# Fifty-two weight tiles cast to HBM one token block later, in an attention and feed-forward kernel on eight cores

## The chip, the cores and the metric

The kernel runs on all eight cores of one Trainium2 chip. Every core does the same work on its own 2048 of the 16384 tokens, and the cores do not talk to each other. The time is that of the slowest core, in microseconds of the device. A profile shows one execution on the slowest core (here core 4).

## The reference, cut to what matters

```
x = x + layernorm(attention(layernorm(x)))          # x: 4 x 4096 x 2048
x = x + layernorm(ffn(layernorm(x)))

attention: per token, 32 channels of width 64. q, k, v = x[c] @ Wqkv[c] + bqkv[c];
           softmax over the channels e of q[c,d] * k[e,d] / 8, separately for every d;
           context with v; out = context @ Wout + bout
ffn:       gate = x @ w_gate.T; up = x @ w_up.T     # 8192 x 2048 each
           silu(gate) * up @ w_down.T               # 2048 x 8192
```

Attention never mixes tokens. The weights of the feed-forward part are float32 in HBM, 192 MB, and the kernel computes with them in bfloat16.

## The kernel before, in words

**Tiles.** The feed-forward weights are cut into 192 tiles of 128 x 2048 (i = 0 to 191): 128 gate and up tiles in turn, then 64 down tiles. The tokens of a core are cut into four *token blocks* of 512 (w = 0 to 3 in the code, block 0 to 3 here). Every block goes through all 192 tiles, so tile n = 192 w + i. One tile is 16 matmuls of 128x128 by 128x512 (L430 for gate and up, L451 for down), and each tile stands in one of five ring buffers `w_sb` (RING). The semaphore `ffn_mm` counts tiles that TensorE has finished.

**Slots.** Attention works on 64 tokens at a time in 8 steps, 256 steps in all. One step of attention is one *slot* g. All engines run the same list of slots, each with its share of the step and of the tiles that stand in the slot. From slot G0 = 71 on, slots also hold tiles: block w has slots 71 + 64 w and the 63 behind it (m = 0 to 63). `first_group(m)` says which tile a slot m starts with: 128 gate and up tiles over 39 slots, three or four a slot, then 64 down tiles over 25 slots. Before slot 71 there is attention only. Block 3 lies behind the last step of attention. A slot starts on TensorE with `context`, which waits for VectorE's weighted sum (L807). The gate and up products of a slot go through four PSUM buffers `fps`; ScalarE makes the sigmoid, VectorE two products per pair of tiles (L814, L825), which free the buffers.

**The last LayerNorm.** The output of block w - 1 gets its LayerNorm and residual on VectorE in slots 2 to 6 of block w, in eight pieces of three instructions (`finish`, L902 to L907; `FINISH_IN` says which slot has which piece). SP stores it from slots 4 to 7 on, and reads the 2 MB of the residual at the block's start.

**How the weights come.** A DMA issued by POOL can cast float32 to bfloat16. There are two ways. A *cast* (L323) copies a tile from the float32 weights to the bfloat16 buffer `wc` in HBM; it counts on one of four semaphores, so at most four are in flight. Later SP loads the tile from `wc` into the ring (L348). A *direct* tile is read by POOL from the float32 weights straight into the ring (L318), once its buffer is free. The kernel before casts tiles 0 to 126 ahead of block 0 (`PRECAST = 127`); tiles 127 to 191 of block 0 are direct, and the first 25 of them are stored from the ring to `wc` by SP (L355); the other 40 are direct and stored again in block 1 (`UNSTORED = 40`). Block 2 and 3 load everything from `wc`.

**What sets the order.** POOL's queue holds the loads of x (64 tokens, for attention), the casts and the direct loads, in the order of `pool_order`: each gets a number, a slot or part of one, and the list is sorted. POOL works it off in order, so an entry that waits holds up all behind it. An x load waits until the LayerNorm five pieces before it has been done (`xn2_done`, L861) and its buffer has been written out. SP's queue is in the order of the slots, two slots ahead.

Of the kernel before, what the change touches and what calls it, by code (L numbers as in the profile page):

```python
# [20 lines left out]
NW = TOK // W  # L21
# [23 lines left out]
G1 = G0 - 1  # L45
G2 = (G1 + 3) // 4 * 4

FINISH_IN = {2: (0,), 3: (1, 2), 4: (3, 4), 5: (5, 6), 6: (7,)}

PRECAST = 127  # L50
UNSTORED = 40


def window_slot(g):
# [5 lines left out]

def first_group(m):

    if m <= GU_SLOTS:
        return m * GU // GU_SLOTS
    return GU + (m - GU_SLOTS) * (GRP - GU) // (WSLOTS - GU_SLOTS)


def groups_of(g):
# [58 lines left out]

def direct(w, i):

    return i >= PRECAST if w == 0 else w == 1 and i >= GRP - UNSTORED  # L130


def stored(w, i):
    return direct(w, i) and (w == 1 or i < GRP - UNSTORED)


def casts_into(n):
# [9 lines left out]
    return f"w_in{b}", 16 * (n // RING + 1 - casts_into(n))  # L147


def store_count(n):  # L150

    return sum(stored(*divmod(t, GRP)) for t in range(n % RING, n, RING))


def pool_order():

    order = []
    for s in range(XR, NS):
        order.append((8 * s - 22, "x", s))
    for n in range(PRECAST):  # L160
        order.append((n / 1.1 - 10 if n < 90 else G0 + 2 + (n - 90) / 1.6, "cast", n))
    for g in range(G0, G0 + 2 * WSLOTS):
        for _, w, i in groups_of(g):
            if direct(w, i):
                order.append((g - 1, "direct", GRP * w + i))
    casts = max(t for t, kind, _ in order if kind == "cast")
    loads = min(t for t, kind, _ in order if kind == "direct")
    assert casts <= loads, (casts, loads)
    return [(kind, n) for _, kind, n in sorted(order)]


def build_program():
# [99 lines left out]
    for i in range(RING):  # L272
        sem[f"w_in{i}"] = nc.alloc_semaphore(f"w_in{i}")
        sem[f"w_cast{i}"] = nc.alloc_semaphore(f"w_cast{i}")
        sem[f"w_out{i}"] = nc.alloc_semaphore(f"w_out{i}")
    for i in range(CAST_SEMS):
        sem[f"cast{i}"] = nc.alloc_semaphore(f"cast{i}")

# [12 lines left out]
    with nc.Block() as block:  # L291
        @block.gpsimd
        def _(p):
            def load_x(s):
                b = s % XR
                if s >= XR:
                    p.wait_ge(sem[f"x2_out{b}"], 16 * (s // XR))
                    p.wait_ge(sem["xn2_done"], s - XR + 1)
                p.dma_start(out=xs[:, b, :, :], in_=xH[s * 128:(s + 1) * 128, :]
                            ).then_inc(sem[f"x_in{b}"], 16)  # L300

            load_x(0)
            p.dma_start(out=wqkv_sb.ap(), in_=wqkv_d).then_inc(sem["wqkv_in"], 16)
            p.dma_start(out=wout_sb.ap(), in_=wout_d).then_inc(sem["wout_in"], 16)
            p.dma_start(out=ident_sb.ap(), in_=ident_d).then_inc(sem["ident_in"], 16)
            p.dma_start(out=ind_sb.ap(), in_=ind_d).then_inc(sem["ind_in"], 16)
            for s in range(1, XR):
                load_x(s)
            for kind, n in pool_order():
                if kind == "x":  # L310
                    load_x(n)
                    continue
                if kind == "direct":
                    b = n % RING
                    p.wait_ge(sem["ffn_mm"], n - RING + 1)
                    if store_count(n):
                        p.wait_ge(sem[f"w_out{b}"], 16 * store_count(n))
                    p.dma_start(out=w_sb[b].ap(), in_=w_source(n % GRP)).then_inc(sem[f"w_cast{b}"], 16)  # L318
                    continue
                b = n % CAST_SEMS  # L320
                if n >= CAST_SEMS:
                    p.wait_ge(sem[f"cast{b}"], 16 * (n // CAST_SEMS))
                p.dma_start(out=wc[n * 128:(n + 1) * 128, :], in_=w_source(n)  # L323
                            ).then_inc(sem[f"cast{b}"], 16)
            for b in range(CAST_SEMS):
                p.wait_ge(sem[f"cast{b}"], 16 * len(range(b, PRECAST, CAST_SEMS)))
            for b in range(XR):
                p.wait_ge(sem[f"x_in{b}"], 16 * len(range(b, NS, XR)))
            for b in range(RING):
                last = GRP * NW - 1 - (GRP * NW - 1 - b) % RING  # L330
                p.wait_ge(sem[f"w_cast{b}"], 16 * casts_into(last))

        @block.sync
        def _(s):
            def load_w(n):
                b = n % RING
                w, i = divmod(n, GRP)
                if n >= RING:
                    s.wait_ge(sem["ffn_mm"], n - RING + 1)
                if store_count(n):  # L340
                    s.wait_ge(sem[f"w_out{b}"], 16 * store_count(n))
                if w == 0:
                    s.wait_ge(sem[f"cast{i % CAST_SEMS}"], 16 * (i // CAST_SEMS + 1))
                elif w == 1 and stored(0, i):
                    s.wait_ge(sem[f"w_out{i % RING}"], 16 * (store_count(i) + 1))
                elif w == 2 and stored(1, i):
                    s.wait_ge(sem[f"w_out{(GRP + i) % RING}"], 16 * (store_count(GRP + i) + 1))
                s.dma_start(out=w_sb[b].ap(), in_=wc[i * 128:(i + 1) * 128, :]  # L348
                            ).then_inc(sem[f"w_in{b}"], 16)

# [679 lines left out]
```

## Time and profile before

| | us |
|---|---|
| three runs | 3659.53, 3662.63, 4154.52 |
| median | 3662.63 |
| the profiled execution | 3658.62 |
| its span on core 4 (other cores 3643.3 to 3655.5) | 3657.1 |
| TensorE busy in it | 3338.5 |
| VectorE busy | 2533.2 |
| ScalarE busy | 1900.3 |

The span is the time from the first to the last instruction on a core, and the profiled execution's own time is a little longer. "Busy" is time with an instruction in the engine; waiting does not count. A row with "<-" names what ended a wait. The third run is far above the other two.

### The profile page before, as it was taken

The page shows a single profiled execution, that of the slowest core. Times are in us where ns is not written, and L with a number is a line of the kernel's source. Part 1 is how long each engine was busy: PE and PEld are TensorE (multiplying, and loading weights), DVE is VectorE, ACT ScalarE, POOL GpSimd, SP SyncE. Part 2 cuts the span into 40 slices and gives each one's busy share as a digit, 9 for nine tenths or more (in the row PEclk, how much of TensorE's full clock was granted, in tenths as well). Part 3 has the DMA queues.
Part 4 walks back from the last instruction along what each step waited for, and adds up shares of the span by engine and source line. Part 5 has one row for each costly group of instructions (what it writes and reads, how often), then busy time and mean ns, then how long its engine had stood idle before and what let it go on. Part 6 is the DMA issues. An engine that isn't in the chain of part 4 may idle for free.

```text
span 3657.1 us, 57112 instructions; the slowest of 8 cores (3643.3 to 3657.1 us)
## 1 busy us (share of the span) xinstructions
PE 3338.5 (91%) x19492; PEld 1588.4 (43%) x19800; DVE 2533.2 (69%) x2870; ACT 1900.3 (52%) x2298; POOL 140.9 (4%) x272
## 2 busy tenths in 40 slices
PE   5777778889998998999999998999999999999996
PEld 4555533334443443444444433444444444444442
DVE  6888867668887789888888779888888532221002
ACT  6888845456664555666665554666655322222100
POOL 1111100000001100000000100000000000000000
PEclk9898889999999999999999999999999999999998
DMA  9999998884479874444446994444443465445444
GB/s 116 114 115 116 114 161 167 166 167 139 139 171 208 138 158 147 146 136 139 141 134 158 218 241 147 145 140 139 136 136 124 141 190 182 155 150 155 149 146 138
DMA packets 161036, 550.74 MB, mean 151 GB/s; under 512 B 17208, under 2 KB 17232, under 8 KB 160624
## 3 DMA queue, kind: packets, MB, share of 16 engines
q1 hardware_dynamic: 122256, 415.37, 36.8%
q0 software_dynamic: 38496, 131.70, 27.9%
q8 instruction: 164, 2.69, 0.3%
q14 instruction: 120, 0.98, 0.1%
HBM read 619.40 MB, written 125.83 MB: 204 GB/s over the span
## 4 chain that ended last, share of the span: by engine, by line
PE 62%; DMA 27%; DVE 5%; issue 3%; ACT 1%; POOL 0%; DVEq 0%; SPq 0%; ACTq 0%; POOLq 0%
PE fps L430 41%; PE fps L451 15%; DMA wc<-wgH 13%; DMA w_sb<-wc 6%; DMA w_sb<-wdH 4%; DMA wc<-w_sb 4%; PE cps L495 2%; DVE es_sb L803 2%; PE sps L549 1%; PE qps L526 1%; ACT es_sb L711 1%; DVE zs_sb L784 1%; DVE zs_sb L781 1%; PE qps L538 1%; PE qps L532 1%
## 5 line engine op out<-in xcount | busy, mean ns | idle before, releaser
L430 PE MATMUL fps<-xn_sb,w_sb 128*128 128x512 bf16 x7989 | 1817.1, 383 | 71.0 <-DMA w_sb<-wc 57.0
L430 PEld LDWEIGHTS fps<-xn_sb,w_sb 128*128 128x128 bf16 x8192 | 788.5, 99 | 1044.6 <-issue 148.9
L451 PE MATMUL fps<-gated_sb,w_sb 128*128 128x512 bf16 x3992 | 909.5, 381 | 31.0 <-DMA w_sb<-wdH 23.5
L711 ACT ACTIVATE es_sb<-es_sb 128x4096 bf16<-128x4096 bf16 x238 | 858.0, 3605 | 0.5 <-DVE es_sb L773 0.4
L451 PEld LDWEIGHTS fps<-gated_sb,w_sb 128*128 128x128 bf16 x4096 | 391.6, 98 | 513.6 <-issue 66.1
L773 DVE TENSOR_TENSOR es_sb<-q_sb,kd_sb 128x4096 bf16<-128x4096 bf16 x238 | 543.6, 2285 | 45.7 <-PE cps L495 41.6
L803 DVE TENSOR_TENSOR es_sb<-es_sb,u_sb 128x4096 bf16<-128x4096 bf16 x238 | 545.5, 2292 | 25.5 <-DVE u_sb L799 0.9
L590 ACT ACTIVATE e_sb<-fps 128x512 f32<-128x512 f32 x256 | 152.3, 595 | 759.0 <-PE fps L430 758.6
L814 DVE TENSOR_TENSOR m_sb<-m_sb,fps 128x512 bf16<-128x512 bf16 x256 | 175.1, 684 | 426.7 <-ACT m_sb L604 426.6
L784 DVE TENSOR_TENSOR zs_sb<-zs_sb 128x1024 bf16<-128x1024 bf16 x558 | 262.1, 470 | 58.7 <-DVE zs_sb L781 0.5
L495 PE MATMUL cps<-es_sb,wout_sb 128*64 128x512 bf16 x1164 | 184.6, 414 | 116.7 <-DVE es_sb L803 85.8
L611 ACT ACTIVATE xn_sb<-fps 128x512 bf16<-128x512 f32 x64 | 38.0, 594 | 398.6 <-PE fps L451 398.6
L807 DVE TENSOR_TENSOR es_sb<-es_sb 128x2048 bf16<-128x2048 bf16 x185 | 226.6, 1225 | 19.2
L781 DVE TENSOR_TENSOR zs_sb<-es_sb 128x2048 bf16<-128x2048 bf16 x185 | 225.2, 1218 | 0.0
L825 DVE TENSOR_TENSOR gated_sb<-m_sb,fps 128x512 bf16<-128x512 bf16 x256 | 175.5, 686 | 38.5 <-PE fps L430 35.1
L604 ACT ACTIVATE m_sb<-e_sb 128x512 bf16<-128x512 f32 x256 | 161.2, 630 | 39.7 <-ACT e_sb L590 3.0
L590 ACT ACTIVATE e_sb<-e_sb 128x512 f32<-128x512 f32 x256 | 161.4, 630 | 24.1 <-ACT e_sb L590 0.7
L590 ACT ACTIVATE rz_sb<-zf_sb 128x128 bf16<-128x128 bf16 x186 | 56.1, 302 | 222.8 <-DVE zf_sb L788 222.8
L890 DVE TENSOR_TENSOR gated_sb<-mean_sb 128x512 f32<-128x512 f32 x4 | 2.7, 686 | 229.4 <-ACT mean_sb L629 229.4
L549 PE MATMUL sps<-xs_sb,ones_sb 128*128 128x128 bf16 x1536 | 111.1, 230 | 47.0 <-ACT xs_sb L669 46.7
L495 PEld LDWEIGHTS cps<-es_sb,wout_sb 128*64 128x64 bf16 x1164 | 51.7, 113 | 215.8 <-issue 207.7
L799 DVE TENSOR_TENSOR u_sb<-v_sb,rz_sb 128x128 bf16<-128x128 bf16 x256 | 56.4, 220 | 111.2 <-ACT rz_sb L706 110.8
(72 smaller groups left out, 1909.3 us busy)
## 6 DMA issues: line engine op xcount, KB each, us to landing
w_sb<-wc SPq DMA_DIRECT2D x663, 512.0 KB, 3.6
w_sb<-wdH POOLq DMA_DIRECT2D x104, 512.0 KB, 11.2
wc<-w_sb SPq DMA_DIRECT2D x65, 512.0 KB, 11.2
wc<-wgH POOLq DMA_DIRECT2D x64, 512.0 KB, 20.3
wc<-wuH POOLq DMA_DIRECT2D x63, 512.0 KB, 20.3
yT<-gated_sb SPq DMA_DIRECT2D x16, 1024.0 KB, 7.0
xs_sb<-xH POOLq DMA_DIRECT2D x32, 256.0 KB, 8.2
x2w<-xs_sb SPq DMA_DIRECT2D x32, 256.0 KB, 4.8
```

What stands on the lines that cost most here:

```text
L430: mm = t.matmul(out=fps[(i + 2) % 4].ap(), lhsT=w_sb[n % RING].ap()[:, ft * 128:(ft + 1) * 128], rhs=xn2_sb[w % 2].ap()[:, ft * W:(ft + 1) ...
L451: mm = t.matmul(out=fps[2 + dt % 2].ap(), lhsT=w_sb[n % RING].ap()[:, sh * 128:(sh + 1) * 128], rhs=gated[:, h * W:(h + 1) * W], start=(h ...
L495: mm = t.matmul(out=jt(cps[b].ap()[64 * par:64 * par + 64, :]), lhsT=wout_sb.ap()[:, 64 * par:64 * par + 64], rhs=es4(g)[:, j, 16 * b + pa ...
L590: a.activation(**kw).then_inc(sem["act_chain"], 1)
L711: a.activation(out=es, in_=es, func=AF.Exp, scale=0.125).then_inc(sem["exp_done"], 1)
L773: v.tensor_tensor(out=es4(g), in0=q.unsqueeze(2).broadcast_to([128, 2, 32, TS]), in1=kd.unsqueeze(1).broadcast_to([128, 2, 32, TS]), op=AL ...
L781: link(v.tensor_add(out=zs, in0=es[:, :, 0:16, :], in1=es[:, :, 16:32, :]))
L784: link(v.tensor_add(out=zs[:, :, 0:n, :], in0=zs[:, :, 0:n, :], in1=zs[:, :, n:2 * n, :]))
L803: v.tensor_tensor(out=es, in0=es, in1=u, op=ALU.mult).then_inc(sem["p_done"], 1)
L807: v.tensor_add(out=es[:, 0, :, :], in0=es[:, 0, :, :], in1=es[:, 1, :, :]).then_inc(sem["pre_done"], 1)
L814: v.tensor_mul(out=m, in0=m, in1=fps[(i + 2) % 4].ap()).then_inc(sem["t1_done"], 1)
L825: v.tensor_mul(out=gated[:, h * W:(h + 1) * W], in0=m_sb[n % 2].ap(), in1=fps[(i + 2) % 4].ap()).then_inc(sem["gated_done"], 1)
```

## The change

Tiles 127 to 139 are also cast ahead (`PRECAST = 140`), so in block 0 tiles 140 to 191 are direct, 52 of them. Nothing is stored from the ring any more. The 52 tiles are cast to `wc` by POOL during block 1, each once `ffn_mm` has reached `paced(n)`: from tile 194 on, five casts for every twelve tiles, the last at 316. Blocks 1, 2 and 3 load all tiles from `wc`. In `pool_order` the numbers of x loads and casts change. `first_group` gives slots 2 to 6 of every block 22 gate and up tiles, where they had 16, and the other 34 slots the remaining 106.

```diff
+FINISH_TILES = 22
-PRECAST = 127
-UNSTORED = 40
+PRECAST = 140
+LEAD = 88
...
-    if m <= GU_SLOTS:
-        return m * GU // GU_SLOTS
-    return GU + (m - GU_SLOTS) * (GRP - GU) // (WSLOTS - GU_SLOTS)
+    if m > GU_SLOTS:
+        return GU + (m - GU_SLOTS) * (GRP - GU) // (WSLOTS - GU_SLOTS)
+    heavy = sum(q in FINISH_IN for q in range(m))
+    share = GU - FINISH_TILES
+    plain = GU_SLOTS - len(FINISH_IN)
+    return heavy * FINISH_TILES // len(FINISH_IN) + (m - heavy) * share // plain
...
-    return i >= PRECAST if w == 0 else w == 1 and i >= GRP - UNSTORED
+    return w == 0 and i >= PRECAST
+def paced(n):
+    if n < PRECAST:
+        return 12 * (n - LEAD) // 5
+    return GRP + 2 + 12 * (n - PRECAST) // 5
...
+def slot_of(n):
+    w, i = divmod(n, GRP)
+    return G0 + WSLOTS * w + max(m for m in range(WSLOTS) if first_group(m) <= i)
...
     for s in range(XR, NS):
-        order.append((8 * s - 22, "x", s))
-    for n in range(PRECAST):
-        order.append((n / 1.1 - 10 if n < 90 else G0 + 2 + (n - 90) / 1.6, "cast", n))
-    for g in range(G0, G0 + 2 * WSLOTS):
-        for _, w, i in groups_of(g):
-            if direct(w, i):
-                order.append((g - 1, "direct", GRP * w + i))
...
+        order.append((8 * s - 20, "x", s))
+    for n in range(GRP):
+        order.append(((n / 1.1 - 7 if n <= LEAD else G0 + (n - LEAD) / 1.9) if n < PRECAST else slot_of(paced(n)), "cast", n))
+    for i in range(PRECAST, GRP):
+        order.append((slot_of(i - RING) + 0.5, "direct", i))
...
                     p.wait_ge(sem["ffn_mm"], n - RING + 1)
-                    if store_count(n):
-                        p.wait_ge(sem[f"w_out{b}"], 16 * store_count(n))
...
                 b = n % CAST_SEMS
+                if n >= PRECAST:
+                    p.wait_ge(sem["ffn_mm"], paced(n))
                 if n >= CAST_SEMS:
...
-                if w == 0:
+                if w == (0 if i < PRECAST else 1):
                     s.wait_ge(sem[f"cast{i % CAST_SEMS}"], 16 * (i // CAST_SEMS + 1))
-                elif w == 1 and stored(0, i):
-                    s.wait_ge(sem[f"w_out{i % RING}"], 16 * (store_count(i) + 1))
...
-            def store_w(n):
-                b = n % RING
-                i = n % GRP
-                s.wait_ge(sem[f"w_cast{b}"], 16 * casts_into(n))
-                s.dma_start(out=wc[i * 128:(i + 1) * 128, :], in_=w_sb[b].ap()
-                            ).then_inc(sem[f"w_out{b}"], 16)
...
-                    if n >= 3 and stored(*divmod(n - 3, GRP)):
-                        store_w(n - 3)
```

POOL's queue from the end of the casts ahead to the last x loads, in the kernel before (x loads read `xH`; `w_sb<-wdH` is a direct tile):

```order
L299 DMA xs_sb<-xH 128x1024 x2
L318 DMA w_sb<-wuH 128x2048
L318 DMA w_sb<-wdH 128x2048 x15
L299 DMA xs_sb<-xH 128x1024
L318 DMA w_sb<-wdH 128x2048 x20
L299 DMA xs_sb<-xH 128x1024
L318 DMA w_sb<-wdH 128x2048 x21
L299 DMA xs_sb<-xH 128x1024
L318 DMA w_sb<-wdH 128x2048 x8
L299 DMA xs_sb<-xH 128x1024 x6
L318 DMA w_sb<-wdH 128x2048 x11
```

Six x loads (20 to 25) stand together between the direct tiles of block 0 and those of block 1. The same place in the changed kernel, a little further on (`wc<-wdH` is a cast of a down tile):

```order
L317 DMA w_sb<-wdH 128x2048 x21
L300 DMA xs_sb<-xH 128x1024
L317 DMA w_sb<-wdH 128x2048 x3
L324 DMA wc<-wdH 128x2048 x9
L300 DMA xs_sb<-xH 128x1024
L324 DMA wc<-wdH 128x2048 x11
L300 DMA xs_sb<-xH 128x1024
L324 DMA wc<-wdH 128x2048 x11
L300 DMA xs_sb<-xH 128x1024
L324 DMA wc<-wdH 128x2048 x10
L300 DMA xs_sb<-xH 128x1024
L324 DMA wc<-wdH 128x2048 x10
```

The x loads 20 to 24 now stand one by one among the casts of block 1, and each casting entry waits for a count of finished tiles. Further up in the queue, x load 12 stood behind cast 91 and stands behind cast 97; load 13 behind 104, now 112; load 14 behind 117, now 127; load 15 behind 126, now 139.

SP's queue at the tail of block 1 in the kernel before (`wc<-w_sb` is the store of a direct tile, `x2w<-xs_sb` the spill of 64 tokens for the residual):

```order
L348 DMA w_sb<-wc 128x2048
L355 DMA wc<-w_sb 128x2048 x16
L360 DMA x2w<-xs_sb 128x1024
L355 DMA wc<-w_sb 128x2048 x21
L360 DMA x2w<-xs_sb 128x1024
L348 DMA w_sb<-wc 128x2048
```

And in the changed kernel:

```order
L343 DMA w_sb<-wc 128x2048 x21
L348 DMA x2w<-xs_sb 128x1024
L343 DMA w_sb<-wc 128x2048 x20
L348 DMA x2w<-xs_sb 128x1024
L343 DMA w_sb<-wc 128x2048 x21
```

The stores are gone, and loads stand in their place.

TensorE in slots 139 and 140, which are slots 4 and 5 of block 1, in the kernel before (`cps` is the context, `qps` the projections of the next 64 tokens; 16 matmuls into `fps` are one tile):

```order
L495 MATMUL cps<-es_sb,wout_sb 64x512 x4
L430 MATMUL fps<-xn_sb,w_sb 128x512 x16
L526 MATMUL qps<-ind_sb,brow_sb 128x512
L532 MATMUL qps<-xn_sb,wqkv_sb 128x64 x8
L430 MATMUL fps<-xn_sb,w_sb 128x512 x32
L495 MATMUL cps<-es_sb,wout_sb 64x512 x4
L430 MATMUL fps<-xn_sb,w_sb 128x512 x16
L526 MATMUL qps<-ind_sb,brow_sb 128x512
L538 MATMUL qps<-xn_sb,wqkv_sb 128x64 x8
L430 MATMUL fps<-xn_sb,w_sb 128x512 x32
```

And in the changed kernel:

```order
L480 MATMUL cps<-es_sb,wout_sb 64x512 x4
L415 MATMUL fps<-xn_sb,w_sb 128x512 x16
L511 MATMUL qps<-ind_sb,brow_sb 128x512
L517 MATMUL qps<-xn_sb,wqkv_sb 128x64 x8
L415 MATMUL fps<-xn_sb,w_sb 128x512 x64
L480 MATMUL cps<-es_sb,wout_sb 64x512 x4
L415 MATMUL fps<-xn_sb,w_sb 128x512 x16
L511 MATMUL qps<-ind_sb,brow_sb 128x512
L523 MATMUL qps<-xn_sb,wqkv_sb 128x64 x8
L415 MATMUL fps<-xn_sb,w_sb 128x512 x48
```

Slot 4 has five tiles where it had three, slot 5 four where it had three. Slots 2 to 7 hold 4, 4, 5, 4, 5 and 3 tiles; before they held 3, 4, 3, 3, 3 and 4.

## Rows read from the trace of the kernel before

**Rows 1.** The page's first part, TensorE and the others: busy us, share, instructions.
```profile
PE 3338.5 (91%) x19492; PEld 1588.4 (43%) x19800; DVE 2533.2 (69%) x2870; ACT 1900.3 (52%) x2298; POOL 140.9 (4%) x272
```

**Rows 2.** DMA view of 100 to 470 us: issues, KB each, median us to landing.
```profile
wc<-wuH POOLq DMA_DIRECT2D x36, 512.0 KB, 19.9
```

**Rows 3.** DMA view of 490 to 570 us: queues (packets, MB, share), issues.
```profile
q0 software_dynamic: 1838, 6.47, 65.0%
q1 hardware_dynamic: 1842, 6.70, 34.8%
...
w_sb<-wc SPq DMA_DIRECT2D x13, 512.0 KB, 27.1
wc<-wgH POOLq DMA_DIRECT2D x6, 512.0 KB, 25.1
wc<-wuH POOLq DMA_DIRECT2D x5, 512.0 KB, 24.7
```

**Rows 4.** Waits of 480 to 830 us: us in total, times, longest.
```profile
PE fps L430 <- DMA w_sb<-wc: 55.5, 32, 3.3
```

**Rows 5.** Stretches: length, busy PE, PEld, DVE, ACT, POOL, clock, DMA share, GB/s.
```profile
480.20:826.60 346.40, 289.18 (x1462) 124.91 (x1491) 231.80 (x276) 169.67 (x213) 18.61 (x36) 0.94 0.87 166
2272.60:2548.50 275.90, 272.95 (x1479) 123.02 (x1507) 242.07 (x292) 169.60 (x215) 1.58 (x3) 1.00 0.47 141
```

**Rows 6.** Timeline of POOL from 555 us: start, us, instruction, idle before.
```profile
559.92 0.52 POOL L323 DMA_DIRECT2D wc<-wgH  x1 [6.30 <-DMA wc<-wgH]
614.84 0.55 POOL L299 DMA_DIRECT2D xs_sb<-xH  x1 [54.41 <-DVE xn_sb L861]
```

**Rows 7.** Stretches: slots 110 to 120, 174 to 184, 121 to 134, 185 to 198.
```profile
1064.50:1196.50 132.00, 120.73 (x639) 52.43 (x653) 102.75 (x114) 63.50 (x71) 15.31 (x29) 0.96 1.02 206
1877.90:1996.90 119.00, 116.13 (x639) 51.56 (x653) 102.61 (x115) 63.56 (x71) 4.76 (x10) 1.00 0.57 143
1196.50:1350.60 154.10, 151.69 (x859) 68.67 (x874) 132.05 (x148) 85.01 (x96) 18.46 (x35) 1.00 0.78 136
1996.90:2167.90 171.00, 156.31 (x857) 69.14 (x872) 132.12 (x148) 85.18 (x96) 18.47 (x35) 0.98 1.02 220
```

**Rows 8.** DMA view of 1990 to 2160 us, direct tiles with stores.
```profile
w_sb<-wdH POOLq DMA_DIRECT2D x33, 512.0 KB, 12.4
wc<-w_sb SPq DMA_DIRECT2D x33, 512.0 KB, 11.3
```

**Rows 9.** DMA view of 1225 to 1340 us, direct tiles without stores.
```profile
w_sb<-wdH POOLq DMA_DIRECT2D x25, 512.0 KB, 6.3
```

**Rows 10.** Waits of 1950 to 2170 us.
```profile
POOL w_sb L318 <- DMA wc<-w_sb: 129.4, 29, 9.1
```

**Rows 11.** Stretches: slots 2 to 7 and 8 to 13 of block 1, 2 to 7 of block 2.
```profile
1374.50:1471.50 97.00, 85.49 (x438) 37.82 (x448) 89.41 (x110) 50.56 (x65) 0.53 (x1) 0.93 0.50 153
1471.50:1548.20 76.70, 74.91 (x407) 33.66 (x414) 65.76 (x79) 48.02 (x61) 0.00 (x0) 1.00 0.46 138
2193.50:2288.70 95.20, 82.71 (x438) 36.83 (x446) 87.92 (x107) 48.70 (x65) 0.53 (x1) 0.95 0.51 153
```

**Rows 12.** Timeline of TensorE in slots 140 and 141, slots 5 and 6 of block 1.
```profile
1416.38 0.62 PE L495 MATMUL cps<-es_sb,wout_sb 128*64 128x512 bf16 x4 [1.87 <-DVE es_sb L807]
...
1422.74 7.07 PE L430 MATMUL fps<-xn_sb,w_sb 128*128 128x512 bf16 x32
1435.86 1.06 PE L495 MATMUL cps<-es_sb,wout_sb 128*64 128x512 bf16 x4 [6.05 <-DVE es_sb L807]
```

**Rows 13.** Timeline of VectorE in slot 140: the product that finishes an up tile.
```profile
1428.97 0.69 DVE L825 TENSOR_TENSOR gated_sb<-m_sb,fps 128x512 bf16<-128x512 bf16 x1
```

**Rows 14.** DMA view of 1600 to 1880 us, the body of block 1.
```profile
q1 hardware_dynamic: 10620, 37.93, 43.2%
...
w_sb<-wc SPq DMA_DIRECT2D x70, 512.0 KB, 3.4
```

**Rows 15.** The x loads (L299) over the whole span.
```profile
DMA to landing us min/median/max: 3.8/8.2/27.5
```

More of the change, by code:

```diff
@@ L35 @@
 GU_SLOTS = 39
+FINISH_TILES = 22
+FINISH_IN = {2: (0,), 3: (1, 2), 4: (3, 4), 5: (5, 6), 6: (7,)}
 FIRST = -2 * STEPS
@@ L46 @@
 G2 = (G1 + 3) // 4 * 4
-FINISH_IN = {2: (0,), 3: (1, 2), 4: (3, 4), 5: (5, 6), 6: (7,)}
-PRECAST = 127
-UNSTORED = 40
+PRECAST = 140
+LEAD = 88
 def window_slot(g):
@@ L128, in direct @@
 def direct(w, i):
-    return i >= PRECAST if w == 0 else w == 1 and i >= GRP - UNSTORED
-def stored(w, i):
-    return direct(w, i) and (w == 1 or i < GRP - UNSTORED)
+    return w == 0 and i >= PRECAST
[6 more added lines that the diff above has]
+    return G0 + WSLOTS * w + max(m for m in range(WSLOTS) if first_group(m) <= i)
 def casts_into(n):
@@ L147, in arrival @@
     return f"w_in{b}", 16 * (n // RING + 1 - casts_into(n))
-def store_count(n):
-    return sum(stored(*divmod(t, GRP)) for t in range(n % RING, n, RING))
 def pool_order():
@@ L158, in pool_order @@
     for s in range(XR, NS):
-        order.append((8 * s - 22, "x", s))
-    for n in range(PRECAST):
-        order.append((n / 1.1 - 10 if n < 90 else G0 + 2 + (n - 90) / 1.6, "cast", n))
-    for g in range(G0, G0 + 2 * WSLOTS):
-        for _, w, i in groups_of(g):
-            if direct(w, i):
-                order.append((g - 1, "direct", GRP * w + i))
-    casts = max(t for t, kind, _ in order if kind == "cast")
-    loads = min(t for t, kind, _ in order if kind == "direct")
-    assert casts <= loads, (casts, loads)
+        order.append((8 * s - 20, "x", s))
[3 more added lines that the diff above has]
+        order.append((slot_of(i - RING) + 0.5, "direct", i))
     return [(kind, n) for _, kind, n in sorted(order)]
@@ L274, in build_program @@
         sem[f"w_cast{i}"] = nc.alloc_semaphore(f"w_cast{i}")
-        sem[f"w_out{i}"] = nc.alloc_semaphore(f"w_out{i}")
     for i in range(CAST_SEMS):
@@ L325, in _ @@
             for b in range(CAST_SEMS):
-                p.wait_ge(sem[f"cast{b}"], 16 * len(range(b, PRECAST, CAST_SEMS)))
+                p.wait_ge(sem[f"cast{b}"], 16 * len(range(b, GRP, CAST_SEMS)))
             for b in range(XR):
@@ L339, in load_w @@
                     s.wait_ge(sem["ffn_mm"], n - RING + 1)
-                if store_count(n):
-                    s.wait_ge(sem[f"w_out{b}"], 16 * store_count(n))
-                if w == 0:
+                if w == (0 if i < PRECAST else 1):
                     s.wait_ge(sem[f"cast{i % CAST_SEMS}"], 16 * (i // CAST_SEMS + 1))
-                elif w == 1 and stored(0, i):
-                    s.wait_ge(sem[f"w_out{i % RING}"], 16 * (store_count(i) + 1))
-                elif w == 2 and stored(1, i):
-                    s.wait_ge(sem[f"w_out{(GRP + i) % RING}"], 16 * (store_count(GRP + i) + 1))
                 s.dma_start(out=w_sb[b].ap(), in_=wc[i * 128:(i + 1) * 128, :]
                             ).then_inc(sem[f"w_in{b}"], 16)
-            def store_w(n):
-                b = n % RING
-                i = n % GRP
-                s.wait_ge(sem[f"w_cast{b}"], 16 * casts_into(n))
-                s.dma_start(out=wc[i * 128:(i + 1) * 128, :], in_=w_sb[b].ap()
-                            ).then_inc(sem[f"w_out{b}"], 16)
             def spill(c):
@@ L405, in _ @@
                 s.wait_ge(sem[f"w_in{b}"], 16 * (last // RING + 1 - casts_into(last)))
-                s.wait_ge(sem[f"w_out{b}"], 16 * store_count(GRP * NW + (b - GRP * NW) % RING))
             for b in range(XR):
```

## The prediction

> **What bounds the kernel now.** I read the page's busy shares first, then a table of stretches, then the DMA view of single stretches, then the waits. TensorE is busy for 91% of the span [rows 1], so a change can win only where TensorE idles or runs at the lower clock, and loses where it adds such places. Each of the four token blocks works through 192 weight tiles, and a tile beside attention takes 275.9 / 69 = 4.0 us where nothing disturbs it: that is slots 7 to 27 of block 2, 69 tiles, in the second row of [rows 5], with TensorE busy 272.95 us at a clock of 1.00. Four places differ from that:
>
> - *Front of block 0.* Casts run beside the tile loads. Alone, casts take all the DMA: twice 36 in 370 us, 5.14 us each (one half stands in [rows 2]). Beside loads, 80 us held 13 loads and 11 casts [rows 3]: one tile per 6.2 us instead of 4.0, or (80 - 13 x 4.0) / 11 = 2.5 us lost per cast. TensorE's waits name the loads [rows 4]. The whole stretch (slots 71 to 91, 68 tiles) took 346.4 us, the first row of [rows 5], where 68 x 4.0 = 272 would do: 74 us lost. POOL issued 36 DMAs in it (x36 in that row), two of them x loads, and about three casts were in flight from before: 37 casts, 2.0 us each. It is less than 2.5 because x loads stop the cast queue in between (54.4 us once, [rows 6]), and the five-deep ring fills again.
> - *Tail of block 0.* Slots 110 to 120 hold tiles that are loaded directly and stored back; 132.0 us against 119.0 for the same slots of block 1, which load from wc: the first two rows of [rows 7].
> - *Tail of block 1.* Slots 185 to 198 hold direct tiles with stores: 171.0 us against 154.1 for the same slots of block 0, direct but without stores: the last two rows of [rows 7]. A direct load lands 12.4 us after its issue and the store takes 11.3 more [rows 8], and the next load waits for the store [rows 10]; with both, a buffer of the five is held too long. Without stores a direct load lands in 6.3 us [rows 9].
> - *The slots with the last LayerNorm* (slots 2 to 7 of blocks 1 and 2). 97.0 and 95.2 us for 20 tiles; the next six slots of block 1 need 76.7 for 19 [rows 11], so 80.2 with one more. TensorE waits there for VectorE's weighted sum, 1.87 and 6.05 us in front of two contexts [rows 12], idles 11.5 and 12.5 us in all, and is granted 0.93 and 0.95 of its clock, so for part of the stretch 1.2 instead of 2.4 GHz.
>
> **The change, term by term.**
>
> *13 casts more in front (127 to 139).* They run beside the tile loads of block 0 like the 37 before them, at 2.0 (mean) to 2.5 us (marginal, since each refill of the ring is already spent): 26 to 33, I take **+30**. The x loads stand 6 to 10 casts later in the queue from load 12 on (load 13 behind cast 112, before it was 104), but wait for the same LayerNorms, so the queue still stops and the casts come in three bursts again. The x loads 5 to 11, before tile 0, come up to two casts earlier than before and can only land earlier: 0.
>
> *Tail of block 0.* The 25 stores go and 52 tiles instead of 65 are direct: what is lost is the difference of the two rows, **-13**; at least the time that TensorE idled there, 132.0 - 120.7 = 11, at most a little over the difference, 15.
>
> *Tail of block 1.* The 40 direct tiles and their stores become loads from wc: the difference of the rows, **-17**, between the idle time, 171.0 - 156.3 = 15, and 19, since the first two of the 40 tiles stand ahead of the stretch. On SP 65 store issues go and 53 loads come; on POOL 53 direct loads go and 65 casts come. SP no longer waits for stores to finish, nothing else on it moves.
>
> *52 casts in block 1.* They are let go one by one as tiles finish, 5 per 12 tiles, one every 9.6 us. What they want of the DMA queues: a cast 5.14 us [rows 2], 2.4 loads at 43.2% of 280 us / 70 = 1.7 us each [rows 14], together 9.3; or, by the shares beside each other [rows 3], 0.650 x 80 / 11 = 4.7 and 0.348 x 80 / 13 = 2.1 per load, 9.8. So the body of the block is just about full, 97 to 102%. In front of it 4 MB of output and 2 MB of residual come on top while the ring is 16 us (four tiles) ahead. At 97% the loss is near 0; at 102% it is 0.2 x 51 = 10, and for the front up to 20 more. I take **+12**, nearer the lower end, because a cast is let go only by finished tiles: if tiles are late, so are casts, and no burst of four queues as in block 0. Range 0 to 30.
>
> The Trainium skill ("DMA: Bandwidth & Descriptors", Queues, rings and completion order) says that each DMA engine takes turns between the queues with work, a packet at a time. The trace agrees for block 0: 13 loads to 11 casts. By that rule alone the new casts would hold up loads as in block 0, paced or not, and the term would be +130; that is the slow rival below. Against it, the Trainium skill ("HBM Reference", Specifications (TRN2)) gives about 358 GB/s to a core: 2.8 MB per cast period would by estimate take 7.9 us of 9.6, and the term would be 0. No run here shows that limit.
>
> *More tiles beside the last LayerNorm.* Slots 2 to 7 of a block hold 25 tiles instead of 20. Elsewhere five tiles cost 5 x 3.5 = 17.5 us (32 matmuls, two tiles, took 7.07, [rows 12]). Here they fill the gaps; but one of them falls into slot 2, where there is none (3.5), and each costs VectorE 0.69 us [rows 13], 3.4 in all, on an engine without pause there; I let 2 of it show. Gain 17.5 - 3.5 - 2 = 12 per block, for blocks 1 and 2 **-24**. Upper end: all of the excess goes, 97.0 - 80.2 = 16.8 and 15.0, -32. Lower end: slots with five tiles run into the four PSUM buffers, which VectorE frees only after its LayerNorm pieces; then 4 each, -8. In block 3 there is no attention, and in block 0 the front is set by the loads: 0.
>
> Sum: 30 - 13 - 17 + 12 - 24 = -12. The profiled execution took 3658.6 us, so 3646.6; it was 4.0 below the median, so about **3650**.
>
> **Rivals.**
>
> 1. *Block 1 turns into a second block 0* (slower). If the loads take turns with every cast, 52 x 2.5 = 130 in place of 12: 3768. For it: 97 to 102% leaves no room, and rows 3 show 1:1. Against: in block 0 four casts were always in flight; here a cast's wait on finished tiles keeps it to one or two. It decides from the point where a cast and 2.4 loads need more than 9.6 us together. Chance 0.08.
> 2. *The x loads come late behind paced casts* (slower). Load 21 stands behind cast 159, which waits for tile 46 of block 1, in slot 14; its squares stand in slot 17 (152 in all): 2.5 slots of 12.8 us, 32 us. Landing takes 8.2 us, 27.5 at most [rows 15]. If it took 45, the five loads among the casts would cost 13 each, 65: 3715. Chance 0.03.
> 3. *The extra casts of block 0 fall where the DMA rests* (faster). Its share over the front is 0.87, not 1 [rows 5]. Then the 30 is 0: 3620. Against: the rests are where the cast queue stands behind an x load, and the casts stand behind it too. Chance 0.12.
> 4. Of the four things that the change is said to do, "first casts unpaced" does nothing: the casts of block 0 wait for no tile before or after. It has no term.
>
> **Numbers.** The forecast has 0.77. Its own bounds: 26 - 15 - 19 + 0 - 32 = -40 and 33 - 11 - 15 + 30 - 8 = +29. With rival 3 and part of the worse costs in block 1 the range is 3615 to 3700. A difference of 2%, 73 us, is about what a measurement of this kernel tells from no change. Faster by more needs under 3589, more than all gains with no cost: 0.02. Slower by more needs above 3736, rival 1 alone: 0.08. Within: 0.90.
>
> **What would show it.** Right: the stretch of 68 tiles at the front of block 0 takes some 375 us; the direct tiles of block 0 and all of block 1's tail run at 4.0 to 4.2 us; block 1 shows a DMA share near 1 with a few us of waits for loads; slots 2 to 7 of blocks 1 and 2 take about 102 us for 25 tiles at a clock nearer 1. Wrong: waits for loads all through block 1's gate and up tiles, ScalarE waiting for x, or five-tile slots that wait for VectorE's products.

## The result and the profile after

The changed kernel takes 0.9967 of the time before, with an interval of 0.9953 to 0.998. That is a gain of some 12 us, well inside the 2% that count as no change. The medians of all eight runs each are 3653.34 and 3664.97 us; the forecast was about 3650. The profiled execution took 3647.53 us with a span of 3646.0 on core 3; before it was 3658.62 and 3657.1 on core 4. So 11 us went, where the sum said 12. Some executions of most kernels here have one die at a clearly lower clock and take longer, mostly some 4000 us; the ratios with their intervals and the tables below leave them out.

The page of the changed kernel: busy time of the engines (us, share of the span, instructions), the costliest group of TensorE with its idle time and what ended it, and all the ways in which tiles now move.

```profile
PE 3362.5 (92%) x19800; PEld 1593.8 (44%) x19800; DVE 2532.8 (69%) x2870; ACT 1900.6 (52%) x2298; POOL 146.8 (4%) x284
...
L415 PE MATMUL fps<-xn_sb,w_sb 128*128 128x512 bf16 x8192 | 1842.2, 384 | 86.7 <-DMA w_sb<-wc 77.4
```

TensorE's share is 92% where [rows 1] had 91%. Of the 86.7 us that it idled in front of gate and up tiles, 77.4 ended with a load from `wc`. The next view says where. These are stretches of the changed kernel on core 3 (length, busy PE, PEld, DVE, ACT, POOL, clock, DMA share, GB/s). In order: the first 68 tiles (slots 71 to 90), the whole gate and up part of block 0 (slots 71 to 109), slots 110 to 120, slots 2 to 7 of block 1, slot 8 of block 1, the middle of block 1, slots 185 to 198, and slots 2 to 7 of block 2.

```profile
484.70:845.80 361.10, 296.22 (x1476) 125.65 (x1476) 225.09 (x268) 166.52 (x207) 27.36 (x53) 0.93 0.94 166
484.70:1092.70 608.00, 537.71 (x2796) 233.06 (x2797) 440.64 (x529) 319.01 (x399) 28.44 (x55) 0.96 0.77 159
1092.70:1212.10 119.40, 117.15 (x654) 51.56 (x653) 103.58 (x116) 63.63 (x71) 11.07 (x21) 1.00 0.65 125
1390.10:1499.70 109.60, 100.95 (x526) 44.82 (x526) 95.70 (x120) 52.92 (x71) 6.24 (x12) 0.97 0.86 199
1499.70:1517.30 17.60, 13.48 (x62) 5.55 (x63) 8.95 (x8) 9.10 (x11) 0.52 (x1) 0.90 0.78 229
1593.90:1879.00 285.10, 283.97 (x1564) 126.52 (x1563) 256.66 (x307) 187.64 (x233) 16.79 (x33) 1.00 0.85 189
2014.70:2168.70 154.00, 152.75 (x873) 68.52 (x872) 132.09 (x148) 84.92 (x96) 1.05 (x2) 1.00 0.44 129
2192.60:2295.90 103.30, 99.00 (x529) 44.53 (x528) 92.30 (x115) 53.15 (x71) 0.00 (x0) 0.98 0.56 171
```

The first row answers to the first of [rows 5], the third and the seventh to the first and the last of [rows 7], the fourth and the eighth to the first and the last of [rows 11]. The front of block 0 got longer at a clock of 0.93; the rows behind it, except those of slots 2 to 8 of block 1, are at a clock of 0.98 to 1.00 with TensorE nearly always busy. In the middle of block 1 TensorE idles 1.1 us of 285, with 29 casts beside the loads.

One core can be 3 us off in a stretch, so the terms below are worked out from medians over the eight cores of one execution each. The stretches are cut at the ends of the contexts that open the slots. All in us:

| slots | what is there | before | changed | difference |
|---|---|---|---|---|
| 71 to 109 | front of block 0, casts beside loads | 582.5 | 605.1 | +22.6 |
| 110 to 120 | direct tiles; before with stores | 129.2 | 119.4 | -9.8 |
| 137 to 142 | slots 2 to 7 of block 1; 20 tiles, now 25 | 96.0 | 104.8 | +8.8 |
| 143 to 148 | the next six slots | 77.3 | 83.7 | +6.4 |
| 149 to 173 | rest of gate and up, block 1 | 329.7 | 313.7 | -16.0 |
| 185 to 198 | tail of block 1; before direct, with stores | 171.6 | 154.1 | -17.5 |
| 199, 200 | before the last two direct tiles | 25.4 | 23.9 | -1.5 |
| 201 to 206 | slots 2 to 7 of block 2 | 95.8 | 103.2 | +7.4 |
| 207 to 237 | rest of gate and up, block 2 | 406.1 | 389.1 | -17.0 |

These sum to -16.6; all other stretches moved by less than 1 us. The median of the eight spans went from 3654.1 to 3641.1, by 13, and the slowest core by 11. The medians of the stretches need not add up to the median of the spans, so a term is good to 2 or 3 us.

Four views show how block 0 and block 1 lost what they lost. First the DMA view of 490 to 570 us (queues with packets, MB and share; issues with their number, size and median us to landing; q0 is POOL's queue, q1 that of SP) and TensorE's waits of 480 to 850 us (total, times, longest):

```profile
q0 software_dynamic: 1851, 6.51, 62.1%
q1 hardware_dynamic: 1974, 7.23, 37.8%
...
w_sb<-wc SPq DMA_DIRECT2D x16, 512.0 KB, 22.5
wc<-wgH POOLq DMA_DIRECT2D x7, 512.0 KB, 24.9
wc<-wuH POOLq DMA_DIRECT2D x6, 512.0 KB, 26.0
```
```profile
PE fps L415 <- DMA w_sb<-wc: 66.8, 35, 3.5
```

This is the picture of [rows 3] and [rows 4] again: casts and loads by turns (13 and 16 in 80 us), a load lands after 22.5 us, and TensorE gets a tile every 5 us instead of 4. The waits grew from 55.5 to 66.8 us.

Then TensorE's timeline at the one place of block 1 that got worse (start, us, instruction, idle before it), around the start of slot 8 (the context at 1499.03):

```profile
1487.02 3.61 PE L415 MATMUL fps<-xn_sb,w_sb 128*128 128x512 bf16 x16 [0.50 <-DMA w_sb<-wc]
1493.80 5.30 PE L415 MATMUL fps<-xn_sb,w_sb 128*128 128x512 bf16 x16 [3.17 <-DMA w_sb<-wc]
...
1503.82 5.30 PE L415 MATMUL fps<-xn_sb,w_sb 128*128 128x512 bf16 x16 [4.17 <-DMA w_sb<-wc]
...
1509.62 7.07 PE L415 MATMUL fps<-xn_sb,w_sb 128*128 128x512 bf16 x32
```

Three tiles wait for their loads, 7.8 us in all, and two of them then take 5.30 us instead of 3.6: TensorE idled, and the granted clock (0.67 over each of these two tiles, 0.90 over slot 8) was in part the lower one of 1.2 GHz. After that the loads are in time until the block's end. What else moved there, 1424 to 1518 us:

```profile
w_sb<-wc SPq DMA_DIRECT2D x20, 512.0 KB, 10.1
wc<-wdH POOLq DMA_DIRECT2D x8, 512.0 KB, 11.1
yT<-gated_sb SPq DMA_DIRECT2D x4, 1024.0 KB, 20.1
```

Loads, casts and the four 1 MB stores of block 0's output came together, and a load took 10.1 us to land.

### The profile page after: what moved, and what is told of

Read it like the earlier page. It is cut to its first block, busy times and chain, and to the rows that moved or that the text cites. A ratio compares the mean times of both kernels' runs of the same rounds, so it can differ in the third digit from the quotient of the medians.

```text
span 3646.0 us, 56831 instructions; the slowest of 8 cores (3630.1 to 3646.0 us)
## 1 busy us (share of the span) xinstructions
PE 3362.5 (92%) x19800; PEld 1593.8 (44%) x19800; DVE 2532.8 (69%) x2870; ACT 1900.6 (52%) x2298; POOL 146.8 (4%) x284
## 4 chain that ended last, share of the span: by engine, by line
PE 68%; DVE 11%; DMA 8%; issue 7%; ACT 5%; DVEq 0%; ACTq 0%; POOL 0%; SPq 0%; POOLq 0%
PE fps L415 39%; PE fps L436 18%; DMA w_sb<-wc 7%; DVE es_sb L788 4%; PE cps L480 3%; ACT es_sb L696 3%; PE sps L534 2%; PE qps L511 2%; DVE zs_sb L769 1%; DVE zs_sb L766 1%; PE fps L496 1%; PE qps L523 1%; DVE es_sb L758 1%; PE qps L517 1%; DVE es_sb L792 1%
## 5 line engine op out<-in xcount | busy, mean ns | idle before, releaser
L415 PE MATMUL fps<-xn_sb,w_sb 128*128 128x512 bf16 x8192 | 1842.2, 384 | 86.7 <-DMA w_sb<-wc 77.4
L792 DVE TENSOR_TENSOR es_sb<-es_sb 128x2048 bf16<-128x2048 bf16 x185 | 226.6, 1225 | 19.6 <-DVE es_sb L788 0.5
L534 PEld LDWEIGHTS sps<-xs_sb,ones_sb 128*128 128x128 bf16 x1536 | 103.4, 105 | 64.9 <-issue 48.6
```

What stands on the lines that cost most here:

```text
L415: mm = t.matmul(out=fps[(i + 2) % 4].ap(), lhsT=w_sb[n % RING].ap()[:, ft * 128:(ft + 1) * 128], rhs=xn2_sb[w % 2].ap()[:, ft * W:(ft + 1) ...
L534: mm = t.matmul(out=sps.ap()[:, 2 * TS * at:2 * TS * (at + 1)] .rearrange("p (a t) -> p a t", a=2), lhsT=ones_sb.ap(), rhs=xs[:, r:SQ + 1: ...
L792: v.tensor_add(out=es[:, 0, :, :], in0=es[:, 0, :, :], in1=es[:, 1, :, :]).then_inc(sem["pre_done"], 1)
```

## The experiments

Theory A holds that the front of block 0 loses because four casts are always in flight: they take every second turn from the loads, and what counts is how the casts are let go, not how many there are. Theory B holds that the DMA has no room for casts beside loads, however they are let go. Two smaller questions: what the fuller slots are worth by themselves, and what stalls block 1 around slot 143. All lengths are medians over the eight cores, as above; a length over several stretches is the sum of their medians. Each ratio is to the kernel before, run on the same chip. The runs stand on three chips, e1, e2, e3 and e6 on one, c1, e4, e5 and e7 on the second, c2, e8b, e9 and e10 on the third, and lengths are compared best on one of them: with the same front, slots 71 to 109 took 599.8 us in e6 and 607.5 in e10.

### Pace the casts of the front: e1_front_paced

```diff
-        order.append(((n / 1.1 - 7 if n <= LEAD else G0 + (n - LEAD) / 1.9) if n < PRECAST else slot_of(paced(n)), "cast", n))
+        order.append((n / 1.1 - 7 if n <= LEAD else slot_of(paced(n)), "cast", n))
...
-                if n >= PRECAST:
+                if n > LEAD:
```

> The changed kernel, but the casts 89 to 139 also wait for finished tiles, five casts per twelve tiles from tile 0 of block 0 on. Theory A (a cast costs 2.0 to 2.5 us when casts stand four deep in the queue, because then one load gets through per cast; one at a time it hides): the 51 casts lose at most 15 us instead of about 100, so the front of block 0 (68 tiles) takes 275 to 300 us instead of some 370, and the time falls by 70 to 95 to 3555 to 3580. Rival B (a cast costs what its bytes cost, in whatever order): 51 casts still fall into the same tiles, the time stays within 10 us of the changed kernel.

Measured: 0.976 of the kernel before (0.9737 to 0.9784), lowest run 3554.97. Slots 71 to 109 took 517.2 us instead of 605. The stretch and the DMA view of 490 to 570 us:

```profile
484.70:1000.60 515.90, 511.83 (x2796) 228.47 (x2797) 439.69 (x529) 318.76 (x399) 30.62 (x59) 0.99 0.81 190
```
```profile
q1 hardware_dynamic: 2729, 9.95, 47.8%
q0 software_dynamic: 1458, 5.32, 46.5%
...
w_sb<-wc SPq DMA_DIRECT2D x19, 512.0 KB, 10.1
wc<-wgH POOLq DMA_DIRECT2D x6, 512.0 KB, 12.3
wc<-wuH POOLq DMA_DIRECT2D x5, 512.0 KB, 12.9
```

The same casts are done in this stretch and cost almost nothing: 128 tiles at 4.0 are 512, and TensorE is busy 511.83 of 515.90 us. The DMA moved 15.35 MB in 80 us where the changed kernel moved 13.81 (the sums of the two queues and some small ones), and 19 loads went instead of 16. Theory A holds, B falls. Against the changed kernel's 0.9967, the ratio 0.976 is some 76 us, where the stretch shows 88: on this chip the unpaced front was shorter (599.8 and 597.5 in e6 and e2), and the pair that stands on one chip, c1 and e7 below, gives 605.0 and 516.6.

### Take the pace from block 1: e2_back_unpaced

```diff
-                if n >= PRECAST:
-                    p.wait_ge(sem["ffn_mm"], paced(n))
```

> The changed kernel without the wait of the 52 later casts for finished tiles; they are held up by the x loads between them only. Theory A: they stand four deep beside the loads and cost 2.0 to 2.5 us each like the casts in front, 80 to 115 us more than the changed kernel, 3730 to 3765, with TensorE waiting for loads at the end of block 0 and through block 1. Rival B: within 10 us of the changed kernel.

Measured: 1.0226 (1.0201 to 1.0251), 3725 us. Slots 135 and 136 took 71.9 us instead of 23.9, slots 137 to 173 together 535.6 instead of 502.2. Against a block without any stall (e6, below: 23.9 and 493.8) that is 90 us for 52 casts, 1.7 each on average. The DMA view of 1364 to 1437 us, from the first tiles of block 1 on, and TensorE's longest wait there:

```profile
q0 software_dynamic: 1849, 6.46, 69.1%
q1 hardware_dynamic: 1848, 5.01, 30.1%
...
wc<-wdH POOLq DMA_DIRECT2D x11, 512.0 KB, 24.4
w_sb<-wc SPq DMA_DIRECT2D x7, 512.0 KB, 57.4
gated_sb<-x2w SPq DMA_DIRECT2D x1, 2048.0 KB, 60.3
```
```profile
1431.09 5.24 PE L413 MATMUL fps<-xn_sb,w_sb 128*128 128x512 bf16 x16 [39.48 <-DMA w_sb<-wc]
```

Eleven casts against seven loads, and a load lands after 57 us. The wait of 39.48 us is for the first load that SP issues behind the 2 MB read of the residual; so casts and residual hold it up together, and 1.7 is a mean over the block, not what each cast cost. So rival 1 of the prediction is a real mechanism, but it needs the unpaced queue. Against the changed kernel the ratios differ by 2.6%, some 94 us, inside the 80 to 115 that were expected; the 3725 lie below the expected 3730 because this chip is faster with the kernel before too (3641 to 3646 us).

### The slots of the last LayerNorm as before: e3_even_slots

```diff
-    if m > GU_SLOTS:
-        return GU + (m - GU_SLOTS) * (GRP - GU) // (WSLOTS - GU_SLOTS)
-    heavy = sum(q in FINISH_IN for q in range(m))
...
+    if m <= GU_SLOTS:
+        return m * GU // GU_SLOTS
+    return GU + (m - GU_SLOTS) * (GRP - GU) // (WSLOTS - GU_SLOTS)
```

> The changed kernel with the gate and up tiles spread evenly over 39 slots as before. If the fuller slots beside the last LayerNorm are worth 11 to 12 us in each of blocks 1 and 2: 20 to 26 us more than the changed kernel, about 3674, with TensorE idle again 11 to 12 us in slots 2 to 7 of block 2. If block 2 became shorter for another reason (its loads, the missing stores): no difference.

Measured: 1.0018 (1.0006 to 1.0031). By the ratios that is some 19 us more than the changed kernel, just under the 20 to 26 expected. Block 2 loses 10, where 11 to 12 were expected: slots 201 to 237 take 502.3 us, against 492.3 in the changed kernel. Block 1 loses nothing, 503.4 against 502.2: the 9 us of the fuller slots go, but so does the stall, since slots 143 to 148 take 76.8 us (77.3 in the kernel before, also with 19 tiles) with the same casts and the same stores. The DMA view of 1424 to 1518 us shows faster loads and faster stores than the changed kernel had:

```profile
w_sb<-wc SPq DMA_DIRECT2D x20, 512.0 KB, 6.5
wc<-wdH POOLq DMA_DIRECT2D x8, 512.0 KB, 9.4
yT<-gated_sb SPq DMA_DIRECT2D x3, 1024.0 KB, 11.6
```

I had not foreseen that the fuller slots are one of the stall's conditions. The two blocks make 11 of the 19 us. The front, 607.3 us beside 599.8 and 597.5 in e6 and e2 on the same chip, may hold the rest; e4, with the fuller slots in the kernel before, shows no such gain in front (584.0 against 582.5), so this stays open.

### The fuller slots alone in the kernel before: e4_before_packed

The kernel before with `FINISH_TILES = 22` and the changed `first_group`, nothing else.

> The kernel before with the fuller slots beside the last LayerNorm alone (22 tiles in slots 2 to 6). If they are worth 11 to 12 us in each of blocks 1 and 2 when no casts run there: 20 to 24 us less than the kernel before, and both blocks show it. If the gain needs the missing stores: less than 10 us.

Measured: 0.9947 (0.9927 to 0.9966), about -19 us, just under the 20 to 24 expected. Slots 137 to 173 take 494.0 us instead of 503.0, slots 201 to 237 take 491.3 instead of 501.9: 9.0 and 10.6 us. The stretch of slots 137 to 142:

```profile
1372.60:1477.40 104.80, 99.13 (x519) 44.62 (x528) 92.70 (x115) 52.95 (x71) 0.00 (x0) 0.97 0.54 167
```

TensorE idles 5.7 us there, where it idled 11.5 [rows 11], and the clock rose from 0.93 to 0.97.

### Thirteen casts fewer in front: e5_precast127

```diff
-PRECAST = 140
+PRECAST = 127
```

This has 65 direct tiles in block 0, none stored, and 65 casts in block 1.

> The changed kernel with 127 tiles cast ahead as before, so 65 direct tiles in block 0 and 65 casts in block 1. If each cast more in front costs 2.0 to 2.5 us and a paced one in block 1 next to nothing: 26 to 33 us less than the changed kernel, shown by tile 127 of block 0 ending that much earlier. If the front's loss does not depend on the number of casts (the x loads set it): within 8 us of the changed kernel.

Measured: one run that counts, 3626.81 us, against 3648.58 for the changed kernel on the same chip, so -22, without an interval, where 26 to 33 were expected. Slots 71 to 109 took 583.3 us against 605.0: -21.7, or 1.7 per cast, with only the number of casts and what stands behind them in the queue changed. Slots 110 to 120 took 119.4 all the same, with as many direct tiles as before but none stored: it was the stores that made them longer before.

### Let the casts of block 1 start later: e6_back_later and e10_back_later_again

```diff
-    return GRP + 2 + 12 * (n - PRECAST) // 5
+    return GRP + 36 + 12 * (n - PRECAST) // 5
```

The first of the 52 casts now waits for tile 36 of block 1, 34 tiles later than before (the expectation names the 34 as the tile).

> The changed kernel with the 52 later casts starting at tile 34 of block 1 instead of tile 2, same spacing. If the one stall of block 1 (about 11 us at tiles 28 to 32) comes from casts beside the output of block 0 on the same DMA engines: it goes, 8 to 11 us less than the changed kernel, about 3643. If the casts cost their 11 us wherever they run: no difference.

Measured: 0.9965 (0.9949 to 0.998), by the ratio alone no better than the changed kernel on another chip. But slots 143 to 148 took 75.7 us instead of 83.7, so the stall is gone. The DMA view of 1424 to 1518 us:

```profile
w_sb<-wc SPq DMA_DIRECT2D x23, 512.0 KB, 4.8
yT<-gated_sb SPq DMA_DIRECT2D x4, 1024.0 KB, 7.3
wc<-wdH POOLq DMA_DIRECT2D x2, 512.0 KB, 6.1
```

To compare it with the changed kernel on one chip, both ran again.

> The changed kernel with the 52 later casts starting at tile 36 of block 1, once more. In the traces it loses 8 to 10 us less in slots 143 to 148; if that is all that differs, it is 7 to 11 us faster than the changed kernel on the same chip, 0.2 to 0.3%. The earlier run of it alone stood at the same ratio as the changed kernel on another chip; if that holds on one chip, the stall is given back elsewhere.

Measured: 0.9945 (0.9925 to 0.9964), runs of 3637.18 to 3644.48. The changed kernel beside it (c2 below) has its runs at 3648.38 and above: 11 us between the lowest of each, 12 between the medians. The stall is gone here too, 75.7.

### The changed kernel again: c1_changed and c2_changed_again

> The changed kernel itself again, beside the other kernels of this call, so that they are compared on one chip. Expected 0.995 to 0.998 of the kernel before, with block 1 losing about 10 us at its tiles 28 to 32 and slots 2 to 7 of block 2 taking some 103 us for 25 tiles.

Measured: one run that counts, 3648.58, without an interval; slots 71 to 109 took 605.0 and slots 143 to 148 took 85.8.

> The changed kernel once more, beside the later start of the next run on the same chip: 0.995 to 0.998 of the kernel before.

Measured: 0.9996 (0.9966 to 1.0025). Eight of the ten runs behind it lie at 3648.38 to 3657.65; the other two, 3678.22 and 3681.68, blur the ratio. Slots 71 to 109 took 607.6, slots 143 to 148 took 84.1. The stages are those of the first trace in both.

### Both mended: e7_both_paced_later

The edits of e1 and e6 together.

> The changed kernel with the casts 89 to 139 paced by tiles of block 0 and the 52 later casts starting at tile 36 of block 1. If the two effects add: 8 to 11 us less than with the front paced alone, so 85 to 105 us less than the changed kernel, about 3540 to 3550. If the later start is worth nothing in time (the earlier run of it alone was not clearly faster): the same as with the front paced alone, about 3555.

Measured: 0.9715 (0.9683 to 0.9747), median 3553.15, runs of 3548.29 to 3568.93, so faster than both kernels by some 100 us; against c1 on the same chip it is 95, inside the 85 to 105 expected. The front took 516.6, slots 143 to 148 took 75.7. TensorE's share and its costliest group in the page:

```profile
PE 3340.6 (94%) x19800; PEld 1592.8 (45%) x19800; DVE 2530.8 (71%) x2870; ACT 1899.8 (53%) x2298; POOL 146.8 (4%) x284
...
L415 PE MATMUL fps<-xn_sb,w_sb 128*128 128x512 bf16 x8192 | 1817.2, 381 | 15.6 <-DVE gated_sb L810 9.2
```

Of the 77.4 us of waiting for loads nothing is left that this row would name.

### One cast in flight, without a pace: e8b_one_in_flight

```diff
+                if LEAD + 5 <= n < PRECAST:
+                    p.wait_ge(sem[f"cast{(n - 1) % CAST_SEMS}"], 16 * ((n - 1) // CAST_SEMS + 1))
```

> The changed kernel, but each cast from 93 to 139 waits until the cast before it has landed, so one is in flight instead of four; no wait for tiles. If the depth of four is what keeps the loads from their turns: slots 71 to 109 fall from about 605 us by 40 or more, towards the 517 of the paced front. If any cast in progress takes every second turn from the loads: they stay within 20 us of 605.

Measured: one run that counts, 3557.18 us, without an interval. Slots 71 to 109 took 510.7 us, against 607.6 in c2 on the same chip. POOL's timeline (idle before an issue, and what ended it) and the DMA view of 490 to 570 us:

```profile
504.42 0.52 POOL L326 DMA_DIRECT2D wc<-wuH  x1 [7.71 <-DMA wc<-wgH]
512.60 0.52 POOL L326 DMA_DIRECT2D wc<-wgH  x1 [7.67 <-DMA wc<-wuH]
```
```profile
q0 software_dynamic: 1450, 5.01, 48.0%
q1 hardware_dynamic: 2716, 9.91, 45.7%
...
w_sb<-wc SPq DMA_DIRECT2D x20, 512.0 KB, 6.8
wc<-wgH POOLq DMA_DIRECT2D x5, 512.0 KB, 8.6
wc<-wuH POOLq DMA_DIRECT2D x4, 512.0 KB, 7.8
```

Each cast waits for the one ahead of it and for nothing else; 20 loads get through in 80 us, one per 4.0 us. No pace by tiles is needed: it is enough that only one cast is in flight. With one in flight the casts also go more slowly (9 in 80 us instead of 13), and in e1 too (11); these runs do not tell the depth of the queue from the rate that it gives.

The packets show what the pace changes. With four casts in flight the two queues move about a packet each in turn: 1838 to 1842 before [rows 3], 1851 to 1974 in the changed kernel, 1849 to 1848 in e2. With the pace it is 1458 to 2729, with one in flight 1450 to 2716. The DMA share is near its top in all of them (the two queues together make 99.9% in the changed kernel, 94.3% in e1 and 93.7% in e8b), so it is not free DMA time that the loads gain but turns that the casts do not take. The casts then run on for longer: the last one of the front is issued 359 us after the start of slot 71 in the changed kernel, 414 us in e8b.

### Still fuller slots: e9_packed25

e7 with `FINISH_TILES = 25`.

> The kernel with both groups of casts paced and the later ones starting at tile 36, with 25 instead of 22 gate and up tiles in slots 2 to 6 of every block, five a slot. Slot 5 still idles some 4 us with four tiles. If a fifth fits into that gap: 2 to 4 us less per block, 4 to 8 in all. If five tiles a slot run into the PSUM buffers that VectorE frees after its LayerNorm pieces: no gain, or up to 8 us more.

Measured: 0.9712 (0.9692 to 0.9731), the same as e7. Slots 137 to 142 take 112.6 us instead of 104.8, and slots 143 to 173 give back exactly that: 494.2 against 494.3 in all. The cover beside the last LayerNorm is used up at 22 tiles.

One in flight together with the later start in block 1 was not run.

## Why the prediction was right, point by point

The sum of -12 against the -11 of the profiled executions is nearer than its terms are: the front came out 7 us and the casts of block 1 4 us better than forecast, the tail of block 0 and the fuller slots together 9 worse. That the sum is so near is in part luck.

- **13 casts more in front, +30 (26 to 33): the mechanism was right, the price too high.** The front lost 22.6 us, below the lower bound. The step that failed is the price of 2.0 to 2.5 us per cast; e5 gives 1.7 and the change itself 22.6 / 13 = 1.7 (less cleanly, since it also moved some casts: 50 are issued in this stretch, 34 before and 37 in e5); the mean in e2 is 1.7 too. Its lower value, 2.0, was a mean over the first 68 tiles; over all of slots 71 to 109 the kernel before lost 582.5 - 128 x 4.0 = 70.5 us, 1.9 for each of the 37 casts, and the marginal price is below the mean, not above it. The forecast of 375 us for the 68 tiles came out at 361.1: 14.7 us more than the first row of [rows 5], and the other 8 lay behind them, in part because the fuller slots reach 68 tiles one slot, and so one step of attention, earlier. The x loads came late nowhere (rival 2): ScalarE waits for x twice, 8.2 and 6.0 us, both in the first 20 us of the span. Rival 3, that the extra casts fall where the DMA rests, is out by e5: 13 casts make 21.7 us.
- **Tail of block 0, -13: right in kind, -9.8.** It was read from one core's 132.0 [rows 7], the slowest; the median of the eight was 129.2. The second row of [rows 7], 119.0, was the right model for what is left: 119.4. e5 shows that the stores made the whole of it.
- **Tail of block 1, -17: -17.5**, and another 1.5 in the two slots behind it. The fourth row of [rows 7] against the third was a like stretch with and without stores, and that read directly.
- **The casts of block 1, +12 (0 to 30): +8, and all around slots 143 and 144 (on core 3 from 142 on).** Slots 143 to 148 stand at 83.7 (85.8 and 84.1 in the two repeats) and at 75.7 where the casts start later (e6, e7, e10). Size and place, the front of the block with the output on top, were as said. The body was not "just about full": the DMA share is 0.85. The 29 casts of 1600 to 1880 us took 37.4% of 280 us, 3.6 us each, not the 5.14 that a full cast queue shows [rows 2]; with 2.4 loads at 46.7% x 280 / 70 = 1.9 that is 8.1 of 9.6 us. The prices that failed here are the 5.14 per cast, read where casts run alone, and the 4.7 and 2.1 read from a full queue. These are the rows of that stretch:

```profile
q1 hardware_dynamic: 10296, 36.93, 46.7%
q0 software_dynamic: 4576, 15.95, 37.4%
...
w_sb<-wc SPq DMA_DIRECT2D x70, 512.0 KB, 5.4
wc<-wdH POOLq DMA_DIRECT2D x29, 512.0 KB, 8.1
```

  The Trainium skill ("HBM Reference", Specifications (TRN2)) states about 358 GB/s for a core, from which the prediction's estimate was 7.9 us; the measured 8.1 is close to it, though no run shows that this limit is what sets it. The stall needs the early casts and the fuller slots at once: without the former (e6) or the latter (e3) there is none. That the output's stores are the third condition is read from their landing times (20.1, 7.3 and 11.6 us) and was not tried. Why the fuller slots matter was not tried further either; they ask for 25 tiles in 104 us instead of 20 in 96 while the stores are under way.
- **Fuller slots, -24: -18 to -19.** 9.6 us in block 2; in block 1 9.0 by e4, and in the changed kernel the stall takes back 8 of it. Taking five tiles out of the other slots saved 17.0 to 17.6 us, as the 17.5 said. The step that failed is what they cost beside the last LayerNorm: 7.4 to 8.6 us, not 5.5, because TensorE still idles 4.3 us in slots 2 to 7 of block 2 (103.30 - 99.00 above). The wait for VectorE in slot 5 stayed:

```profile
1440.40 0.62 PE L480 MATMUL cps<-es_sb,wout_sb 128*64 128x512 bf16 x4
1445.96 5.30 PE L415 MATMUL fps<-xn_sb,w_sb 128*128 128x512 bf16 x16 [4.93 <-DVE gated_sb L810]
```

  Here, at the start of slot 5 of block 1, the tile waits 4.93 us for VectorE's product, which frees the PSUM buffer: the lower end of that term, the four buffers, showed in one slot.
- **Rival 1, block 1 as a second block 0:** did not come, and e2 shows why. The wait on finished tiles holds the casts to the rate of the tiles; without it the casts cost 90 us. The Trainium skill ("DMA: Bandwidth & Descriptors", Queues, rings and completion order) says that an engine takes turns between the queues that have work, packet by packet. The trace agrees while four casts are in flight (1851 packets to 1974). The step from there to "paced or not" is the prediction's own and fails: e1 and e8b, at 1458 to 2729 and 1450 to 2716 packets, show that the casts cost almost nothing when fewer are in flight.
- **"First casts unpaced" does nothing:** that was right against the kernel before, which did not pace them either. What pacing them is worth, e1 shows: 88 us (605.1 against 517.2; 605.0 against 516.6 in c1 and e7 on one chip), seven times the whole change.

## What to carry to other kernels

In this kernel a bulk transfer on its own queue beside a ring of loads was priced by how its transfers were let go, not by its bytes: so try letting it go by the consumer's count or one at a time, and starting it after the block's own burst of stores. Where a sum comes out, look at its terms all the same: here errors of some 11 and 9 us cancelled, and the largest loss in the profile, already there before, lay outside the change. Read a stage's length as the median of all cores, since the slowest core of one execution can hold a stage 3 us too long.

## What the runs showed of the hardware

- The same casts, some 50, beside the same 128 tiles took 605 to 608 us with four in flight and 510.7 with one. The one in flight was not too slow either: a median of 8.3 us from one cast to the next, and all casts came in time.
- With four casts in flight the two queues got one packet each in turn (1849 to 1848 in e2), and a load landed after 22.5 us (front of block 0); with one in flight it was 1450 to 2716, and 6.8 us.
- Unpaced casts of POOL held the median load back 57.4 us in front of block 1, with the 2 MB read of the residual beside them, where 4.8 to 6.8 us is the landing time without such a queue.
- In slots 7 and 8 of block 1 a wait of 3 to 4 us for a load was followed by a tile of 5.30 us instead of 3.6, in part at the lower of the two clock levels (granted 0.67 over the tile), so such a wait cost another 1.7 us.
